# Attention at the batch boundary: two V products of the next batch go in front of the out-projections

## The chip, the cores and the metric

The kernel runs on one core of a Trainium2 chip. The metric is the device time of one execution in microseconds. The kernel before has a median of 1302.09 us over three runs.

## The reference, cut to what matters

The model has two layers, each of an attention part and an expert part. The change is in the second layer's attention part. The first layer's output `x` (4 batches of 512 rows, 256 columns) gives the latents, and the context gives the media rows:

```
xn = layer_norm(ctx, ln_media_w, ln_media_b)        # 4 x 512 x 256
zn = layer_norm(_layernorm(x), ln_lat_w, ln_lat_b)  # 4 x 512 x 256
q  = zn @ Wq                                        # 8 heads of 64
kv_in = concatenate([xn, zn], axis=1)               # 1024 keys per batch
k, v = kv_in @ Wk, kv_in @ Wv
out = softmax(q * scale @ k.T) @ v
x = x + tanh(g_xattn[1]) * (out @ Wout)
```

## The kernel before

Five engines run their own instruction lists, written out by hand, each in program order; semaphores (`wait_ge`, `then_inc`) join them. The program runs the first layer's attention ("retention"), a routing stage, the first experts, then `attention()`, a second routing stage and the second experts, which end the program.

`attention()` loops over four batches `b`. PSUM has eight banks of 512 fp32 columns. Scores use banks 0 and 1 for even steps and 2 and 3 for odd ones. Banks 4 and 5 (`BTA`) take the transposed probabilities, bank 6 (`BO`) the attend product, bank 7 (`BP`) the projections. In a batch:

- The V stage makes `KT` = 8 V products, one per 128 keys. `values(b, c)` is six matmuls of 512 columns (`exact`, L1232), as numbers are split in a high and a low part for exactness: high by high, high by low, low by high, over two chunks of the 256 inputs. The product goes to bank `BTA + c % 3`, that is 4, 5 or 6. ScalarE rounds it to its high half (`values_high`, L1434), then VectorE writes the low half (`values_low`, L1542). A product with `c >= 3` waits for the low half of product `c - 3`, which had its bank. Scores 0 and 1 are made behind products 4 and 6.
- The body has 32 steps (8 heads by 4 blocks of 128 rows). A step's scores (L1290) go through row maximum (VectorE, L1547), exponential (ScalarE, L1441), reciprocal and normalisation (GpSimd, L1675), eight transposes on TensorE (L1299, `turn`), a high half by ScalarE (L1451) and a low half by VectorE (L1560). Every two steps there is one attend product of 16 matmuls (`attend`, L1311). Its two halves are added into `AT`: ScalarE copies the lower rows (`low_rows`, L1459) and VectorE adds (`copy_o`, L1567). K and Q of the next heads, and of the next batch, are projected within the body (`project`), and K and Q are moved by SP's transfers.
- The loop over `t` runs four turns longer than the steps. At `t` = 33 the last transposes are made. At `t` = 34 TensorE waits for the last but one `copy_o` (`o_sb`), makes out-projections 0 and 1 (`out_project`, L1318, 8 matmul instructions each), then the last attend product. Behind the loop it waits for the last `copy_o` and makes out-projections 2 and 3. Out-projection `q` goes to bank `q`. VectorE adds each into `X` (`add_y`, L1573), and the count `y_add` tells of it (it starts at 1).
- The next batch's V stage follows. VectorE's order there is: additions 2 and 3, low half 0, four `bn_stats` over the rows just added (`ln_tiles`, L177), low half 1, and so on. In the last batch seven small operations of the normalisation follow low half 1, a square root on ScalarE follows high half 3, and each of square root and exponential then loads its function table.

The inputs of the next batch's V products (`kv`, `W_att`) are complete by the time the next batch's K and Q are projected (`t` = 28 to 32).

Of the kernel before, what the change touches and what calls it, by code (L numbers as in the profile page):

```python
# [35 lines left out]
ALU = mybir.AluOpType  # L36
# [3 lines left out]
P = 128  # L40
B, S, D = 4, 512, 256
KC = D // P
T = B * S // P
TB = S // P
# [3 lines left out]
H, DH = 8, 64  # L48
INNER = H * DH
KEYS = 2 * S  # L50
KT = KEYS // P
# [73 lines left out]
class Program:  # L125
# [960 lines left out]
    def attention(self):  # L1086
# [10 lines left out]
        nc, ins, X, ps = self.nc, self.ins, self.X, self.ps  # L1097
        W, N4 = self.W_att, self.ctx_n
        STEPS = H * TB
# [8 lines left out]
        BO, BP, BTA = 6, 7, 4  # L1108
        R = S // 2
        with ExitStack() as ctx:  # L1110
            sb = lambda name, shape, dt=F32: ctx.enter_context(nc.sbuf_tensor("p_" + name, shape, dt))
            both = ctx.enter_context(nc.sbuf_tensor("p_Ph", [P, 2, KT, 2 * P], F32R, side="right"))
            kv = sb("kv", [P, 2, KC, KEYS], F32R)
            hold = sb("hold", [P, 2, KC, S], F32R)
            val = sb("val", [P, KC, R])
            Wo = sb("Wo", [P, HP, D])
            V2 = sb("V2", [P, KT, H, P], F32R)
# [8 lines left out]
            AT = sb("AT", [P, HP, S])  # L1126
# [16 lines left out]
            project_at |= {NEXT_AT + 2 * i: PROJ + i for i in range(3)}  # L1143
            made_in = lambda b, t: t in project_at and not (b == B - 1 and project_at[t] >= PROJ)
            score_at = {4: 0, 6: 1}

            round_at = {6: 0, 14: 1, 22: 2, 25: 3}
            round_in = lambda b, t: 4 * (b + 1) + round_at[t] if t in round_at and b < B - 1 else None
# [31 lines left out]
            with nc.Block() as block:  # L1180
# [44 lines left out]
                def _(pe):  # L1225
                    made = {"proj": 0, "round": 0}

                    def exact(out, lhs, rhs):

                        parts = [(i, j, k) for i, j in ((0, 0), (0, 1), (1, 0)) for k in range(KC)]  # L1230
                        for n, (i, j, k) in enumerate(parts):
                            mm = pe.matmul(out, lhs(i, k), rhs(j, k), start=n == 0, stop=n == len(parts) - 1)  # L1232
                        return mm

                    def turn_kv(g):

                        b, r = divmod(g, 4)
                        pe.wait_ge(s_media if r < 2 else s_lat, 4 * b + 2 * (r % 2) + 2)
                        if g >= 4:
                            pe.wait_ge(proj_l, made["proj"] + 1)  # L1240
                            pe.wait_ge(kv_aff, 2 * g)
                        for k in range(KC):
                            for i in range(2):
                                j = 2 * (r % 2) + i
                                src = N4[:, j, :] if r < 2 else lat_n(b, j)
                                mm = pe.transpose(ps[:, round_bank(g), k * R + i * P:k * R + (i + 1) * P],
                                                  src[:, k * P:(k + 1) * P], self.ident)
                        mm.then_inc(kv_turned, 1)
                        made["round"] = g + 1

                    def project(b, m):

                        b, m = b + m // PROJ, m % PROJ
                        p, part = m // 3, m % 3
                        w, a = (WQ, S) if part == 2 else (WK, part * S)
                        if m == 0 and b:
                            pe.wait_ge(s_kv, 32 * b)
                        elif m < 2:
                            pe.wait_ge(kv_low, 4 * b + 2 * m + 2)
                        pe.wait_ge(proj_l, b * PROJ + m + 1)  # L1260
                        if made["round"] > 4:
                            pe.wait_ge(kv_aff, 2 * made["round"])
                        exact(ps[:, BP, :], lambda i, k: W[:, i, w, k, p * P:(p + 1) * P],
                              lambda j, k: kv[:, j, k, a:a + S]).then_inc(proj, 1)
                        made["proj"] = b * PROJ + m + 1

                    def values(b, c):

                        if c >= 3:
                            pe.wait_ge(v_l, b * KT + c - 2)  # L1270
                        exact(ps[:, BTA + c % 3, :], lambda i, k: kv[:, i, k, c * P:(c + 1) * P],
                              lambda j, k: W[:, j, WV, k, :]).then_inc(v_ps, 1)

                    def scores(b, t):
                        h, q = t // TB, t % TB
                        p, j = h // 2, h % 2
                        if t % (2 * TB) == 0:
                            if b == 0 and p == 0:
                                pe.wait_ge(proj_l, 3)
                                pe.wait_ge(s_q_first, 1)  # L1280
                            else:

                                pe.wait_ge(kq_in[p % 2], b * (HP // 2 * KQ) + (p // 2 + p % 2) * KQ)
                        if b == 0 and t == TB:
                            pe.wait_ge(proj_l, 4)
                        if t >= 2:
                            pe.wait_ge(s_exp, b * STEPS + t - 1)
                        for c in range(2):
                            for part in range(2):
                                mm = pe.matmul(ps[:, 2 * (t % 2) + c, :], Q2[p % 2][j][:, part, q * P:(q + 1) * P],  # L1290
                                               K2[p % 2][j][:, c * 512:(c + 1) * 512], start=part == 0, stop=part == 1)
                        mm.then_inc(s_ps, 1)
# [22 lines left out]
                    def out_project(b, q):  # L1315

                        for p in range(HP):
                            mm = pe.matmul(ps[:, q, 0:D], AT[:, p, q * P:(q + 1) * P], Wo[:, p, :],  # L1318
                                           start=p == 0, stop=p == HP - 1)
                        mm.then_inc(y_ps, 1)  # L1320

# [29 lines left out]
                    for c in range(3):  # L1351
                        values(0, c)
# [4 lines left out]
                    fill(FILL[3], 0)  # L1357
                    project(0, 2)
                    for b in range(B):
                        for c in range(3 if b == 0 else 0, KT):  # L1360
                            values(b, c)
                            if c in score_at:
                                if score_at[c] == 0:
                                    pe.wait_ge(y_add, b * TB + 1)
                                scores(b, score_at[c])
                        for t in range(STEPS + 4):
                            if 2 <= t < STEPS:
                                scores(b, t)
                            if made_in(b, t):
                                project(b, project_at[t])  # L1370
                            if round_in(b, t):
                                turn_kv(round_in(b, t))
                            if row_in(b, t) is not None:
                                turn_rows(row_in(b, t))
                            if t == 2:
                                pe.wait_ge(v_l, b * KT + KT)
                            if 2 <= t < STEPS + 2:
                                turn(b, t - 2)
                            if t == STEPS + 2:

                                pe.wait_ge(o_sb, b * DOUBLES + DOUBLES)
                                pe.wait_ge(s_exp, b * STEPS + STEPS - 1)
                                pe.wait_ge(s_wo, 16)
                                out_project(b, 0)
                                out_project(b, 1)
                            if t >= 4 and t % 2 == 0:
                                attend(b, (t - 4) // 2)
                        pe.wait_ge(s_exp, b * STEPS + STEPS)
                        pe.wait_ge(o_sb, b * DOUBLES + DOUBLES + 1)
                        out_project(b, 2)  # L1390
                        out_project(b, 3)

                @block.scalar
                def _(act):
# [37 lines left out]
                    def values_high(b, c):  # L1432
                        act.wait_ge(v_ps, b * KT + c + 1)
                        act.copy(V2[:, c, :, 0:DH],  # L1434
                                 ps[:, BTA + c % 3, :].rearrange("p (h d) -> p h d", d=DH)).then_inc(v_h, 1)

                    def softmax_exp(b, t):
                        act.wait_ge(s_max, b * STEPS + t + 1)
# [33 lines left out]
                    for c in range(3):  # L1472
                        values_high(0, c)
# [28 lines left out]
                def _(e):  # L1502
# [36 lines left out]

                    def values_low(b, c):  # L1540
                        e.wait_ge(v_h, b * KT + c + 1)
                        e.tensor_tensor(V2[:, c, :, DH:P], ps[:, BTA + c % 3, :].rearrange("p (h d) -> p h d", d=DH),  # L1542
                                        V2[:, c, :, 0:DH].bitcast(F32), ALU.subtract).then_inc(v_l, 1)

                    def row_max(b, t):
# [24 lines left out]
                    def add_y(b, q):  # L1570
                        e.wait_ge(y_ps, b * TB + q + 1)
                        x = X[:, b * TB + q, :]
                        e.scalar_tensor_tensor(x, ps[:, q, 0:D], self.tg[:, 1:2], x, ALU.mult, ALU.add).then_inc(y_add, 1)  # L1573

                    e.sem_inc(proj_l, 1)
                    e.sem_inc(s_pl, 2)
# [193 lines left out]
```

## Time and profile before

| | us |
|---|---|
| median of three runs | 1302.09 |
| the three runs | 1300.36, 1302.09, 1302.64 |
| the profiled execution | 1295.03 |
| its span in the profile | 1293.3 |
| TensorE busy in the span | 1208.0 (93%) |
| VectorE busy | 898.8 (69%) |
| ScalarE busy | 759.3 (59%) |
| mean granted TensorE clock | 0.989 |

A busy time is the sum of an engine's instructions. Matmuls are pipelined, so the time between two starts is a better price of one than its listed length. "Idle before" is the time from the end of an engine's work before to the start of the instruction, with the instruction that released it.

### The profile page before, as it was taken

The page shows a single profiled execution, that of the slowest core. Times are in us where ns is not written, and L with a number is a line of the kernel's source. Part 1 is how long each engine was busy: PE and PEld are TensorE (multiplying, and loading weights), DVE is VectorE, ACT ScalarE, POOL GpSimd, SP SyncE. Part 2 cuts the span into 40 slices and gives each one's busy share as a digit, 9 for nine tenths or more (in the row PEclk, how much of TensorE's full clock was granted, in tenths as well). Part 3 has the DMA queues.
Part 4 walks back from the last instruction along what each step waited for, and adds up shares of the span by engine and source line. Part 5 has one row for each costly group of instructions (what it writes and reads, how often), then busy time and mean ns, then how long its engine had stood idle before and what let it go on. Part 6 is the DMA issues. An engine that isn't in the chain of part 4 may idle for free. (4 is left out here: it accounts for less than half of the span.)

```text
span 1293.3 us, 22995 instructions
## 1 busy us (share of the span) xinstructions
PE 1208.0 (93%) x6903; PEld 1020.5 (79%) x6904; DVE 898.8 (69%) x1553; ACT 759.3 (59%) x1434; POOL 552.0 (43%) x513
## 2 busy tenths in 40 slices
PE   6998899999998899999999999999987899999995
PEld 4566588888876788778887888788855899999995
DVE  5675666666636888578867887688756576777763
ACT  3112566666636788468855886577713566666662
POOL 0000233333334667256734584395502455555552
PEclk9999999999999999999999999999999999999998
DMA  8602767666712224222422342144049522222221
GB/s 283 244 1 67 275 234 242 234 239 220 259 62 82 66 66 114 66 66 66 115 66 60 71 99 66 32 92 114 9 156 351 168 38 34 40 33 37 37 37 25
DMA packets 54175, 147.68 MB, mean 114 GB/s; under 512 B 10624, under 2 KB 30848, under 8 KB 45920
## 3 DMA queue, kind: packets, MB, share of 16 engines
q1 hardware_dynamic: 41296, 129.56, 32.5%
q0 software_dynamic: 9792, 16.71, 6.5%
q10 hardware_dynamic: 3024, 0.60, 0.2%
q8 instruction: 37, 0.61, 0.2%
q14 instruction: 26, 0.21, 0.0%
HBM read 97.61 MB, written 14.63 MB: 87 GB/s over the span
## 5 line engine op out<-in xcount | busy, mean ns | idle before, releaser
L1675 POOL TENSOR_TENSOR p_Pr<-p_Pr,p_den 128x1024 f32<-128x1024 f32 x128 | 242.6, 1896 | 229.0 <-DVE p_den L1552 228.9
L820 PE MATMUL ps<-e_Ws,e_xT 128*128 128x342 f32 (+1 forms) x1488 | 306.2, 354 | 2.8 <-DVE e_xT L963 2.8
L820 PEld LDWEIGHTS ps<-e_Ws,e_xT 128*128 128x128 f32 x1488 | 247.2, 190 | 23.5 <-issue 3.6
L1451 ACT CAST p_Ph<-ps 128x512 fp32r<-128x512 f32 x256 | 138.2, 591 | 76.7 <-PE ps L1299 76.1
L1560 DVE TENSOR_TENSOR p_Pl<-ps,p_Ph 128x512 fp32r<-128x512 f32 x256 | 164.0, 682 | 22.8 <-ACT p_Ph L1451 22.4
L1547 DVE TENSOR_REDUCE p_nmax<-ps 128x1 f32<-128x1024 f32 x128 | 154.7, 1208 | 12.7 <-PE ps L1290 12.7
L969 DVE TENSOR_TENSOR e_act<-e_act,ps 128x342 f32<-128x342 f32 (+1 forms) x124 | 71.5, 577 | 117.0 <-PE ps L820 110.6
L1441 ACT ACTIVATE p_Pr<-ps,p_nmax 128x1024 f32<-128x1024 f32 x128 | 144.3, 1127 | 13.9 <-DVE p_nmax L1547 13.5
L1290 PE MATMUL ps<-p_K,p_Q 128*128 128x512 f32 x512 | 144.9, 404 | 3.3 <-DMA p_Q<-p_qHL 3.2
L958 DVE TENSOR_TENSOR e_Ws<-W_all,e_Ws 128x684 fp32r<-128x684 f32 x156 | 132.2, 869 | 16.0 <-ACT e_Ws L892 15.9
L1299 PE MATMUL ps<-const,p_Pr 128*128 128x128 f32 x1024 | 135.6, 275 | 7.2 <-DVE p_Pl L1560 4.1
L1299 PEld LDWEIGHTS ps<-const,p_Pr 128*128 128x128 f32 x1024 | 116.3, 140 | 31.6 <-POOL p_Pr L1675 10.3
L1311 PE MATMUL ps<-p_Ph,p_V 128*128 128x256 f32 x512 | 130.5, 293 | 0.0
L892 ACT CAST e_Ws<-W_all 128x684 fp32r x156 | 115.9, 768 | 19.2 <-SPq L795 19.1
L1311 PE MATMUL ps<-p_Pl,p_V 128*128 128x256 f32 x512 | 125.1, 282 | 0.0
L904 ACT COPY e_aT<-ps 128x256 f32<-128x256 f32 (+1 forms) x124 | 56.2, 453 | 109.0 <-PE ps L858 109.0
L850 PE MATMUL ps<-W_all,e_aT 128*128 (+1 forms) x468 | 114.5, 380 | 4.9 <-DVE e_y L977 4.2
L1015 POOL COPY e_from<-gather_idx 128x1 int32 (+1 forms) x64 | 29.8, 466 | 178.3 <-POOLq L490 163.9
L1018 POOL DMA_INDIRECT e_xin<-normed,e_from x64 | 83.4, 1302 | 51.5 <-POOL e_from L1015 51.5
L1290 PEld LDWEIGHTS ps<-p_K,p_Q 128*128 128x128 f32 x512 | 88.0, 189 | 18.2 <-DMA p_Q<-p_qHL 5.1
L1311 PEld LDWEIGHTS ps<-p_Ph,p_V 128*128 128x128 f32 x512 | 97.6, 191 | 0.9
L1311 PEld LDWEIGHTS ps<-p_Pl,p_V 128*128 128x128 f32 x512 | 97.8, 191 | 0.1
(218 smaller groups left out, 1998.6 us busy)
## 6 DMA issues: line engine op xcount, KB each, us to landing
Z<-in_We SPq DMA_DIRECT2D x24, 1024.0 KB, 5.3
e_W<-in_We SPq DMA_DIRECT2D x22, 1024.0 KB, 5.5
W_all<-in_We SPq DMA_DIRECT2D x8, 2136.0 KB, 14.0
p_K<-p_kHL SPq DMA_DIRECT2D x60, 256.0 KB, 4.4
p_Q<-p_qHL SPq DMA_DIRECT2D x60, 256.0 KB, 4.0
W_down<-in_We SPq DMA_DIRECT2D x1, 8192.0 KB, 24.1
p_kv<-p_hold SPq DMA_DIRECT2D x6, 512.0 KB, 5.6
X<-in_x SPq DMA_DIRECT2D x1, 2048.0 KB, 12.3
```

Of the source, the lines that this page charges most:

```text
L820: mm = pe.matmul(out, lhs(i, k), rhs(j, k), start=start and m == 0, stop=stop and m == len(parts) - 1)
L850: mm = pe.matmul(ps[:, BY, 0:D], aT[j % 2][0:cw, c, :], down(ex, j, c, cw), start=j % 2 == 0 and c == 0, stop=j % 2 == 1 and c == len(cks) ...
L892: act.copy(Ws[j % 2][:, 0, piece], raw(act, ex, j, piece)).then_inc(sem, 1)
L958: e.tensor_tensor(Ws[j % 2][:, 1, piece], raw(e, ex, j, piece), Ws[j % 2][:, 0, piece].bitcast(F32), ALU.subtract).then_inc(sem, 1)
L1290: mm = pe.matmul(ps[:, 2 * (t % 2) + c, :], Q2[p % 2][j][:, part, q * P:(q + 1) * P], K2[p % 2][j][:, c * 512:(c + 1) * 512], start=part = ...
L1299: mm = pe.transpose(ps[:, BTA + g, c * P:(c + 1) * P], Pr[t % 3][:, (4 * g + c) * P:(4 * g + c + 1) * P], self.ident)
L1311: mm = pe.matmul(ps[:, BO, 0:2 * P], V2[:, c, h, :], A[d % 2][:, c, :], start=c == 0 and n == 0, stop=c == KT - 1 and n == 1)
L1441: act.activation(Pr[t % 3][:], self.bank(2 * (t % 2), 2), ACT.Exp, bias=nmax[:, t:t + 1], scale=1.0, accum_out=den[:, t:t + 1]).then_inc(s ...
L1451: act.copy(Ph[(t // 2) % 2][:, 4 * g:4 * g + 4, (t % 2) * P:(t % 2 + 1) * P], ps[:, BTA + g, :].rearrange("p (c q) -> p c q", q=P)).then_i ...
L1547: e.tensor_reduce(nmax[:, t:t + 1], self.bank(2 * (t % 2), 2), AX, ALU.max, negate=True).then_inc(s_max, 1)
L1560: e.tensor_tensor(Pl[(t // 2) % 2][dst], ps[:, BTA + g, :].rearrange("p (c q) -> p c q", q=P), Ph[(t // 2) % 2][dst].bitcast(F32), ALU.sub ...
L1675: pool.tensor_tensor(Pr[t % 3][:], Pr[t % 3][:], den[:, t:t + 1].broadcast_to([P, KEYS]), ALU.mult).then_inc(s_norm, 1)
```

## The change

For batches 1 to 3, V products 0 and 1 are written to banks 2 and 3, products 2 to 7 to their old banks; ScalarE and VectorE read them there. They are issued at the end of the batch before: product 0 in front of TensorE's wait for the last but one `copy_o`, product 1 behind the last attend product, in front of the wait for the last `copy_o`. The V stage of these batches begins with product 2. The wait for the exponential of step 32 (the last) is moved up from behind the loop to `t` = 34, in place of the wait for the one before it. Out-projections 2 and 3 go to banks 0 and 1 and each waits for the addition that empties its bank. The orders of ScalarE, VectorE, GpSimd and SP are the same.

```diff
+            value_bank = lambda b, c: 2 + c if b and c < 2 else BTA + c % 3
...
-                        exact(ps[:, BTA + c % 3, :], lambda i, k: kv[:, i, k, c * P:(c + 1) * P],
+                        exact(ps[:, value_bank(b, c), :], lambda i, k: kv[:, i, k, c * P:(c + 1) * P],
...
-                            mm = pe.matmul(ps[:, q, 0:D], AT[:, p, q * P:(q + 1) * P], Wo[:, p, :],
+                            mm = pe.matmul(ps[:, q % 2, 0:D], AT[:, p, q * P:(q + 1) * P], Wo[:, p, :],
...
-                        for c in range(3 if b == 0 else 0, KT):
+                        for c in range(3 if b == 0 else 2, KT):
                             values(b, c)
...
                             if t == STEPS + 2:
-
+                                pe.wait_ge(s_exp, b * STEPS + STEPS)
+                                if b < B - 1:
+                                    values(b + 1, 0)
                                 pe.wait_ge(o_sb, b * DOUBLES + DOUBLES)
-                                pe.wait_ge(s_exp, b * STEPS + STEPS - 1)
                                 pe.wait_ge(s_wo, 16)
                                 out_project(b, 0)
                                 out_project(b, 1)
                             if t >= 4 and t % 2 == 0:
                                 attend(b, (t - 4) // 2)
-                        pe.wait_ge(s_exp, b * STEPS + STEPS)
+                        if b < B - 1:
+                            values(b + 1, 1)
                         pe.wait_ge(o_sb, b * DOUBLES + DOUBLES + 1)
-                        out_project(b, 2)
-                        out_project(b, 3)
+                        for q in (2, 3):
+                            pe.wait_ge(y_add, b * TB + q)
+                            out_project(b, q)
```

In ScalarE's `values_high` and VectorE's `values_low` the bank becomes `value_bank(b, c)`, and in `add_y` it becomes `q % 2`.

## Rows read from the trace of the kernel before

**Rows 1.** The page: busy time of each engine, share of the span, instructions.

```profile
PE 1208.0 (93%) x6903; PEld 1020.5 (79%) x6904; DVE 898.8 (69%) x1553; ACT 759.3 (59%) x1434; POOL 552.0 (43%) x513
```

**Rows 2.** Windows of attention: start:end, length, busy per engine, granted clock, DMA share.

```profile
532.00:545.00 13.00, 9.99 (x57) 8.78 (x56) 3.64 (x8) 1.74 (x4) 0.00 (x0) 1.00 0.41 93
545.00:552.00 7.00, 7.00 (x33) 5.76 (x32) 4.38 (x9) 2.35 (x4) 0.00 (x0) 1.00 0.00 0
545.00:678.00 133.00, 127.90 (x808) 110.73 (x807) 103.33 (x172) 92.88 (x176) 75.09 (x44) 1.00 0.33 76
580.00:600.00 20.00, 20.00 (x135) 17.93 (x134) 17.14 (x30) 15.86 (x31) 11.06 (x8) 1.00 0.24 53
```

**Rows 3.** TensorE's waits in a batch's body (545 to 667): total, times, longest.

```profile
PE ps L1232 <- DVE p_kHL L1517: 0.7, 1, 0.7
```

**Rows 4.** TensorE's timeline at a batch's end: start, length, instruction, [idle before <-releaser].

```profile
531.82 1.09 PE L1299 MATMUL ps<-const,p_Pr 128*128 128x128 f32 x8
534.92 3.72 PE L1318 MATMUL ps<-p_Wo,p_AT 128*128 128x256 f32 x16 [2.01 <-DVE p_AT L1567]
...
540.16 0.28 PE L1311 MATMUL ps<-p_Ph,p_V 128*128 128x256 f32 x1
540.28 0.28 PE L1311 MATMUL ps<-p_Pl,p_V 128*128 128x256 f32 x1
541.56 3.69 PE L1318 MATMUL ps<-p_Wo,p_AT 128*128 128x256 f32 x16 [1.00 <-DVE p_AT L1567]
544.90 7.20 PE L1232 MATMUL ps<-W_att,p_kv 128*128 128x512 f32 x30
551.93 1.07 PE L1290 MATMUL ps<-p_K,p_Q 128*128 128x512 f32 x4
...
556.46 1.52 PE L1232 MATMUL ps<-W_att,p_kv 128*128 128x512 f32 x6
557.82 1.52 PE L1232 MATMUL ps<-p_kv,W_att 128*128 128x512 f32 x6
...
675.08 3.69 PE L1318 MATMUL ps<-p_Wo,p_AT 128*128 128x256 f32 x16 [1.00 <-DVE p_AT L1567]
```

**Rows 5.** VectorE's timeline there.

```profile
534.46 0.42 DVE L1567 TENSOR_TENSOR p_AT<-ps,p_AT 64x256 f32<-64x256 f32 x1
...
538.68 0.48 DVE L1573 SCALAR_TENSOR_TENSOR X<-ps,tg,X 128x256 f32<-128x256 f32 x1 [1.24 <-PE ps L1318]
...
545.29 0.48 DVE L1573 SCALAR_TENSOR_TENSOR X<-ps,tg,X 128x256 f32<-128x256 f32 x1 [1.24 <-PE ps L1318]
547.29 0.69 DVE L1542 TENSOR_TENSOR p_V<-ps,p_V 128x512 fp32r<-128x512 f32 x1 [1.51 <-ACT p_V L1434]
547.90 1.39 DVE L177 BATCH_NORM_STATS2 stats<-X 128x6 f32<-128x256 f32 x4
549.21 1.52 DVE L1542 TENSOR_TENSOR p_V<-ps,p_V 128x512 fp32r<-128x512 f32 x2
```

**Rows 6.** ScalarE's timeline there.

```profile
528.06 1.13 ACT L1441 ACTIVATE p_Pr<-ps,p_nmax 128x1024 f32<-128x1024 f32 x1
529.07 0.21 ACT L1441 ACTIVATION_READ_ACCUMULATOR p_Pr<-ps,p_nmax 128x1 f32 x1
...
540.59 0.37 ACT L1459 COPY p_AT<-ps 64x256 f32<-64x256 f32 x1 [7.00 <-PE ps L1311]
546.67 0.59 ACT L1434 CAST p_V<-ps 128x512 fp32r<-128x512 f32 x1 [5.71 <-PE ps L1232]
```

**Rows 7.** Timeline of all engines after the third boundary.

```profile
816.83 0.17 DVE L187 TENSOR_TENSOR ln_tmp<-stats 128x12 f32<-128x12 f32 x1
...
818.41 1.28 ACT L210 ACT_TABLE_LOAD   x1
...
822.04 1.28 ACT L1441 ACT_TABLE_LOAD   x1
...
829.37 0.96 PE L1232 MATMUL ps<-p_kv,W_att 128*128 128x512 f32 x3 [2.08 <-DVE p_kHL L1517]
```

More of the change, by code:

```diff
@@ L1434, in values_high @@
                         act.copy(V2[:, c, :, 0:DH],
-                                 ps[:, BTA + c % 3, :].rearrange("p (h d) -> p h d", d=DH)).then_inc(v_h, 1)
+                                 ps[:, value_bank(b, c), :].rearrange("p (h d) -> p h d", d=DH)).then_inc(v_h, 1)
                     def softmax_exp(b, t):
@@ L1541, in values_low @@
                         e.wait_ge(v_h, b * KT + c + 1)
-                        e.tensor_tensor(V2[:, c, :, DH:P], ps[:, BTA + c % 3, :].rearrange("p (h d) -> p h d", d=DH),
+                        e.tensor_tensor(V2[:, c, :, DH:P], ps[:, value_bank(b, c), :].rearrange("p (h d) -> p h d", d=DH),
                                         V2[:, c, :, 0:DH].bitcast(F32), ALU.subtract).then_inc(v_l, 1)
@@ L1572, in add_y @@
                         x = X[:, b * TB + q, :]
-                        e.scalar_tensor_tensor(x, ps[:, q, 0:D], self.tg[:, 1:2], x, ALU.mult, ALU.add).then_inc(y_add, 1)
+                        e.scalar_tensor_tensor(x, ps[:, q % 2, 0:D], self.tg[:, 1:2], x, ALU.mult, ALU.add).then_inc(y_add, 1)
                     e.sem_inc(proj_l, 1)
```

## The prediction

> **What bounds the kernel now.** I read the page first: one core, TensorE busy 93% of the span, VectorE 69%, ScalarE 59% [rows 1]. Then I read the stretches. The attention batches repeat every 133.5 us (675.08 - 541.56 in [rows 4]). Inside a batch TensorE is busy without a break (20.00 of 20.00 us in one stretch, 127.90 of 133.00 in the whole of one batch), while the 13 us at a batch's end hold only 9.99 us of TensorE work, 3.64 of VectorE and 1.74 of ScalarE [rows 2]. The list of waits for the body of the batch gives TensorE three waits, the longest 0.7 us [rows 3]. So in the body TensorE itself sets the pace, and time saved ahead of the body is passed on to the end of the batch. The reader is to look at the timeline of the batch's end. TensorE makes the last eight transposes from 531.82, ending by the model at 532.91, then stands 2.01 us until the output rows of the last but one double step are in `AT`. It makes out-projections 0 and 1 (534.92 to 538.29), the last attend product (to 540.4), stands 1.00 us for the last rows of `AT`, makes out-projections 2 and 3 (541.56 to 544.90), and only then starts the next batch's eight V products [rows 4]. The later boundaries have the same two waits (the one of 1.00 us is shown again at 675.08), and only three of the four batch ends have a next batch.
>
> **The price of a V product.** Six 512-column matmuls, 556.46 to 557.82: 1.36 us. Five of them in a row behind the out-projection take 551.93 - 544.90 = 7.03 us, 0.23 more than 6.80. I put the 0.23 down to the changeover from the out-projection's form to this one, and it stays, as product 2 then stands behind the out-projection [rows 4].
>
> **First product (c = 0) into the 2.01 us wait.** It needs bank 2. The last score in it belongs to step 31, whose exponential began at 528.06 and took 1.13 us with 0.21 behind it [rows 6], so the wait on `s_exp`, raised by one step, is met long before. It can start at 532.91 at the latest and ends its issue 1.36 to 1.59 later, at 534.5. The output rows end at 534.46 + 0.42 = 534.88 [rows 5] and the out-projection starts at 534.92 as before. This product costs nothing; its cover is the 2.01 us wait. Without the cover it would cost its 1.36. What is behind it on TensorE is out-projection 0, and nothing reaches that late. ScalarE and VectorE take the product no earlier than before in their own order: ScalarE's next item is the copy at 540.59.
>
> **Second product (c = 1) into the 1.00 us wait.** The last attend matmul starts at 540.28 and they are 0.12 apart, so the next slot is 540.40 and the product is issued by 541.76. Out-projection 2 then starts near 541.78 instead of 541.56: 0.22 late. The bounds are 0 (if the output rows still decide) and 0.59 (from the modelled end, where only 1.00 us is free: 0.36, and a changeover of 0.23 as above). I take 0.22, as start times are the better measured of the two. The Trainium skill (Perfetto Trace Analysis, the section on the Tensor Engine instruction) says that the profiler estimates a matmul's end rather than observing it. By that I count free time from starts, 1.16 us; by the idle figure of the row it is 1.00 us and the sum below would be 0.4 us smaller over three boundaries.
>
> **The new waits.** Out-projections 2 and 3 go to banks 0 and 1 and wait for the additions of 0 and 1. The second of these ends at 538.68 + 0.48 = 539.16 [rows 5], 2.6 us before either wait is reached. Both cost nothing; the cover is the attend product between them. The remaining queues (SP and POOL) get no new work, no transfer is moved, and no V product uses banks that the next batch's score 0 needs. Score 1 needs banks 2 and 3, and product 6, which stands ahead of it, already waits until product 3 has been split.
>
> **What comes due next: VectorE.** Products from 3 on wait for the low half of product c - 3. VectorE does those in order behind the four additions, and behind low half 0 stand four statistics instructions. Before: low half 0 at 547.29, statistics from 547.90, low half 1 from 549.21 to about 549.90, 2.61 after the start of low half 0; product 4 was ready to go at 544.90 + 0.23 + 4 x 1.36 = 550.57, so nobody waited [rows 5]. After: the fourth addition starts 545.29 - 541.56 = 3.73 behind out-projection 2, so 545.51, and ends at 545.99. ScalarE's high half 0 is long made (free from 540.96, product 0 finished at 534.9) and that of product 1 too (541.76 plus the 0.41 that lie between the last issue slot and ScalarE's start, 546.67 - 544.90 - 1.36, plus 0.59: 542.8). So low half 0 runs 545.99 to 546.68 and low half 1 ends at 545.99 + 2.61 = 548.60. TensorE: out-projections until 541.78 + 3.34 = 545.12, product 2 with its changeover until 546.71, product 3 (low half 0 is there at 546.68) until 548.07. Product 4 waits until 548.60 + 0.04 = 548.64 (0.04 lay between VectorE's end at 534.88 and out-projection 0), a stall of 0.57 that was not there before. Score 0 then starts at 550.00 instead of 551.93. What queues behind that wait is score 0 and the start of the batch. Bounds of the stall: 0, and 1.87 if low half 1 came no earlier than the 549.90 of before.
>
> **The sum for one boundary:** two products taken out of the stretch, 2.72; out-projections late, -0.22; new stall, -0.57; gain 1.93 us.
>
> **The third boundary** has more on VectorE and ScalarE: seven small operations behind low half 1 and two function-table loads, after which TensorE stands 2.08 us at 829.37 [rows 7]. That wait hangs on ScalarE from the second table load (822.04) on. It comes after high half 5, whose product starts right behind score 0 and so moves by the same 1.93. Low half 4 moves less, since the first table load waits for the small operations; by the same arithmetic it may hold up product 6 by half a microsecond, but that goes into the 2.08 wait. So 1.93 here too.
>
> Three boundaries give 5.8 us. The body follows TensorE [rows 3], and what comes after attention is issued when attention has ended, so all of it moves along. The profiled execution has 1295.03 us, of which 1293.3 are span and 1.7 lie around it. It would come to 1289.2. It lies 7.1 under the median of the runs; the same 5.8 taken from 1302.09 give **1296.3**.
>
> **The rivals.**
>
> *No stall (chance 0.13).* VectorE is quick enough, or product 3's own wait gives back what product 4's costs. For it: in the 7 us ahead of score 0 VectorE was busy 4.38 us [rows 2]. Against it: additions, low half and statistics lie back to back in the arithmetic above. Gain 2.50 to 2.72 each, 7.5 to 8.2 in all: 1293.9 to 1294.6.
>
> *The wait for `AT` comes back as a wait for banks (0.10).* Low half 1 comes as late as before, 549.90, because something I take as ready on ScalarE or VectorE is not. Product 4 waits until 549.94, score 0 starts at 551.30, gain 0.63 each, 1.9 in all: 1300.2, within what counts as no change. For it: VectorE takes the additions, halves and statistics strictly in program order, and its order isn't changed. Against it: what low half 1 waited for before was product 1 at 547.8, now issued at 541.76.
>
> *Slower (0.03): TensorE's clock.* The two levels are 1.2 and 2.4 GHz, and the batch ends are the kernel's regular pauses of TensorE in this stage. Were the clock lowered once these are filled, work would take twice its time; the point from which that decides is 1.93 us of work per boundary done at the lower level, which eats the gain. Were 5 us of the work from product 1 to score 0 done at the lower level, 5 - 1.93 = 3.1 us would be lost per boundary, 9.2 in all: 1311.3. Against it: the granted clock is 1.00 both where 9.99 of 13 us are busy and where 20.00 of 20 are [rows 2], so a fuller TensorE has kept the upper level in this very stage.
>
> *The change does nothing (0.02).* The product would have to be held by the same wait that it is moved in front of, as when TensorE waits at 532.9 for the score banks. The exponential of step 31 is over by 529.4 [rows 6]. 1302.1.
>
> **How the numbers follow.** Forecast 0.72, with a range of its own of 1295.0 to 1297.8 (out-projections 0 to 0.59 late; stall 0.3 to 0.9). Reaching down over the no-stall case and up over the nearer half of the bank-wait case, with a microsecond for the spread of the runs (1300.36 to 1302.64), the range is 1293.4 to 1299.6. What a measurement here tells from no change is about 0.2%, 2.6 us. Faster by more: forecast, no stall, and a part of the bank case, 0.88. Within: 0.09. Slower: 0.03.
>
> **What would show it.** In the changed profile each of the first three batch ends should have six matmuls of the V product between the transposes and the out-projection, and the wait for `AT` down from 2.01 to some 0.4; six more between attend and out-projection with no wait left there; out-projection 2 starting 6.86 instead of 6.64 us behind out-projection 0; three V products instead of five ahead of score 0; and a new wait of TensorE on VectorE's low half (L1542) of about 0.6 us ahead of product 4. The distance from out-projection 0 to score 0 should fall from 17.01 to about 15.1 us, and the distance from batch to batch from 133.5 to 131.6. I am wrong if that wait is above 1 us or absent, if out-projection 2 starts more than 0.6 late, or if a wait in the body grows by what was saved.

## The result: faster by 0.57% in the first timing, 0.44 and 0.56% in two more

| | us |
|---|---|
| changed kernel, median of 9 runs | 1292.84 (1288.72 to 1294.32) |
| kernel before, median of 9 runs | 1300.36 (1294.58 to 1302.64) |
| ratio | 0.9943, 95% interval [0.9927, 0.9960] |
| ratio when the same kernel was timed again (e1, e8) | 0.9956 [0.9940, 0.9973] and 0.9944 [0.9922, 0.9966] |

The forecast was 5.8 us less and 1296.3 us, with a range of 1293.4 to 1299.6. The direction is right, and 5.8 us (a ratio of 0.9955) lies within all three intervals, but the median lies 0.6 us below the range. The base had moved: the six further runs of the kernel before pulled its median from 1302.09 to 1300.36.

The profiled execution took 1294.32 us with a span of 1292.6, against 1295.03 and 1293.3 before. That is a gain of 0.7 us only, and the reader should not stop there: one execution of each kernel is compared. TensorE's timeline at the first batch end of the changed kernel, columns as in [rows 4] (lines are one or more further down, L1319 is L1318 of before, L1233 is L1232):

```profile
532.40 1.09 PE L1300 MATMUL ps<-const,p_Pr 128*128 128x128 f32 x8
533.25 1.64 PE L1233 MATMUL ps<-W_att,p_kv 128*128 128x512 f32 x6
535.51 3.72 PE L1319 MATMUL ps<-p_Wo,p_AT 128*128 128x256 f32 x16 [0.62 <-DVE p_AT L1571]
...
540.98 1.55 PE L1233 MATMUL ps<-W_att,p_kv 128*128 128x512 f32 x6
542.37 3.61 PE L1319 MATMUL ps<-p_Wo,p_AT 128*128 128x256 f32 x16
545.63 3.18 PE L1233 MATMUL ps<-W_att,p_kv 128*128 128x512 f32 x12
549.06 1.65 PE L1233 MATMUL ps<-W_att,p_kv 128*128 128x512 f32 x6 [0.25 <-DVE p_V L1546]
550.55 1.07 PE L1291 MATMUL ps<-p_K,p_Q 128*128 128x512 f32 x4
```

Each line answers to one in [rows 4]. The first V product stands at 533.25 in the wait for `AT`, which has 0.62 us left of 2.01. The second stands behind the attend product at 540.98, and no wait is left there. Out-projection 2 starts 542.37 - 535.51 = 6.86 us behind out-projection 0 (6.64 before). Ahead of product 4, at 549.06, is the new wait for a low half. From out-projection 0 to score 0 (L1291) it is 15.04 us; before it was 551.93 - 534.92 = 17.01. The gain of this stretch is 1.97 us, and it is 15.0 us at the other boundaries too. VectorE there, beside [rows 5]:

```profile
539.27 0.48 DVE L1577 SCALAR_TENSOR_TENSOR X<-ps,tg,X 128x256 f32<-128x256 f32 x1 [1.24 <-PE ps L1319]
...
546.02 0.48 DVE L1577 SCALAR_TENSOR_TENSOR X<-ps,tg,X 128x256 f32<-128x256 f32 x1 [1.24 <-PE ps L1319]
546.42 0.68 DVE L1546 TENSOR_TENSOR p_V<-ps,p_V 128x512 fp32r<-128x512 f32 x1
547.02 1.40 DVE L177 BATCH_NORM_STATS2 stats<-X 128x6 f32<-128x256 f32 x4
548.33 1.87 DVE L1546 TENSOR_TENSOR p_V<-ps,p_V 128x512 fp32r<-128x512 f32 x3
```

The fourth addition, low half 0, the statistics and low half 1 lie back to back from 546.02 to 549.0, as the working had it. Low half 1 decides when product 4 may start.

So the change does at the boundary what it should, 5.9 us in three. Why is the profiled execution only 0.7 us shorter? From batch to batch the out-projections of before are 133.53, 133.52 and 136.88 us apart. Those of the changed kernel are 131.58, 133.13 and 136.24: the first interval has the whole gain, the other two have 0.4 and 0.6 us of it. Together they lose 2.9 us. Another 2.3 are lost outside these intervals: the first out-projection starts 0.6 us later (535.51 against 534.92), and from the last batch end to the end of the span it is 1.7 us longer; the clock there is 0.98 and 0.97 against 0.99 and 0.98. The waits of TensorE in the second batch's body of the changed kernel (total, times, longest) say why for the second:

```profile
PE ps L1291 <- DMA p_Q<-p_qHL: 2.6, 2, 1.5
```

In the kernel before this was 0.7 us, once. It is gone again in the next profile of the same kernel (0.7). For the third interval the windows of TensorE show a clock of 0.61 for 3 us behind the wait of 2.08 us for K in the last batch:

```profile
826.00:829.00 3.00, 3.00 (x13) 2.52 (x12) 0.81 (x1) 0.30 (x1) 2.87 (x2) 0.61 0.02 5
```

The row behind that wait, and the same one in a profile of the kernel before (e12):

```profile
825.67 2.13 PE L1233 MATMUL ps<-p_kv,W_att 128*128 128x512 f32 x6 [2.08 <-DVE p_kHL L1521]
...
831.73 1.66 PE L1232 MATMUL ps<-p_kv,W_att 128*128 128x512 f32 x6 [2.08 <-DVE p_kHL L1517]
```

To the next wait (transposes that wait for GpSimd) it is 8.88 us from here in the changed kernel and 7.61 to 7.62 in the profiles of before, so this fall cost 1.27 us. The prediction had no term for such falls.

### The profile page after: what moved, and what is told of

Same layout as the page of the kernel before. It is cut to its first block and busy times, and to the rows that moved or that the text cites. A ratio compares the mean times of both kernels' runs of the same rounds, so it can differ in the third digit from the quotient of the medians.

```text
span 1292.6 us, 22995 instructions
## 1 busy us (share of the span) xinstructions
PE 1211.3 (94%) x6903; PEld 1026.5 (79%) x6904; DVE 899.1 (70%) x1553; ACT 759.9 (59%) x1434; POOL 549.1 (42%) x513
## 5 line engine op out<-in xcount | busy, mean ns | idle before, releaser
L820 PEld LDWEIGHTS ps<-e_Ws,e_xT 128*128 128x128 f32 x1488 | 249.9, 192 | 23.7 <-issue 3.3
L1291 PE MATMUL ps<-p_K,p_Q 128*128 128x512 f32 x512 | 145.9, 407 | 4.4 <-DMA p_Q<-p_qHL 4.3
L1291 PEld LDWEIGHTS ps<-p_K,p_Q 128*128 128x128 f32 x512 | 88.9, 191 | 19.3 <-DMA p_Q<-p_qHL 6.2
```

Of the source, the lines that this page charges most:

```text
L820: mm = pe.matmul(out, lhs(i, k), rhs(j, k), start=start and m == 0, stop=stop and m == len(parts) - 1)
```

## The experiments

All are compared with runs of the kernel before on the same chip. "Filled" is a wait that has matmuls in it.

**e1, e8: the changed kernel again.**

> The changed kernel once more, unaltered. Theory A (the mechanism as predicted, sized by the trace at 1.97 us per boundary): 0.45% faster, 5.9 us, and all of the miss is the level and spread of the executions; the distance from out-projection 0 to score 0 is 15.04 us at all three boundaries again. Theory B (the change is worth the 7.5 us that the first timing gave, so some 1.6 us come from a place that the boundary doesn't show): 0.57% faster again. The profile of the changed kernel had a body of batch 2 that was 1.57 us longer, with 2.6 us of waiting for the Q transfer instead of 0.7. Under A that is a matter of the single execution and will be elsewhere or gone in this profile; if it belongs to the change it is there again.

> The changed kernel a third time, for the size alone. Theory A says 0.45% faster (5.9 us) plus what falls of the clock at the unfilled batch ends cost on average: three falls behind eighteen unfilled waits of about 2 us in the nine profiles so far, 1.7 us each, so some 0.8 us for three boundaries: 0.45 to 0.52%. Theory B, 0.57% or more.

Measured: 0.9956 [0.9940, 0.9973], median 1291.83 us against 1297.61, and 0.9944 [0.9922, 0.9966], 1292.36 against 1298.43. The profile of e1 gives 15.05 us from out-projection 0 to score 0 (548.47 - 533.42), and its batch intervals are 131.50, 131.60 and 136.12. The waiting for Q is back to 0.7 us; the last interval again has the fall behind the wait for K, and so has the profile of e8: 1.11 and 0.94 us, counted as above. So all three profiles of the changed kernel have it, and none of the four of the kernel before (before, e5, e11, e12). The mean granted clock of the 13 runs of e1 and e8 is 0.9852, against 0.9848 in the 35 runs of the kernel before beside them: no difference beyond the spread (0.0015 either way). The first and third timings are nearer to theory B's 0.57%, the second to A's 0.45%; no interval excludes either.

**e2: the first product only.** From the change:

```diff
-            value_bank = lambda b, c: 2 + c if b and c < 2 else BTA + c % 3
+            value_bank = lambda b, c: 2 if b and c < 1 else BTA + c % 3
-                        for c in range(3 if b == 0 else 2, KT):
+                        for c in range(3 if b == 0 else 1, KT):
-                        if b < B - 1:
-                            values(b + 1, 1)
```

> Only V product 0 is moved, into the wait of 2.01 us; product 1 stands behind the out-projections. Theory A: out-projection 2 starts 6.64 us behind out-projection 0 as before, no wait for a low half at product 4 (ready at 549.2 against a low half at 548.4 on the clock of before), score 0 is 1.36 us earlier: 15.65 us behind out-projection 0; 4.1 us, 0.31% faster. Theory B: one product carries about half of 7.5, 3.7 us, plus what the place outside gives; the trace distance would be below 15.4.

Measured: 0.9970 [0.9949, 0.9991], and 549.40 - 533.83 = 15.57 us from out-projection 0 to score 0, with no wait for a low half. One product in the 2.01 us wait is worth 1.44 us a boundary.

**e3: one product, in the second wait only.** As e2, but `values(b + 1, 0)` stands where `values(b + 1, 1)` stood, and nothing is in front of the first out-projection.

> Only one V product (0) is moved, into the wait of 1.00 us behind the last attend product; the other stands behind the out-projections. Theory A: out-projection 2 is 0.22 us late, score 0 1.14 us earlier, 15.87 us behind out-projection 0; 3.4 us, 0.26% faster. The two single gains then add to 7.5 us, more than the 5.9 of both, and the difference is the new wait for low half 1. Theory B: the single gains add to what both give together.

Measured: 0.9987 [0.9970, 1.0005], half of what was expected but with it inside the interval. At the first boundary the distance is 548.08 - 532.34 = 15.74 us, a gain of 1.27. The two single gains are 2.71 together, both products give 1.97, and the difference of 0.74 is what theory A puts down to the wait for low half 1; e4 tests it. But at the second boundary, whose 2 us wait is unfilled in this kernel, the out-projections look like this:

```profile
664.69 5.38 PE L1319 MATMUL ps<-p_Wo,p_AT 128*128 128x256 f32 x16 [2.06 <-issue]
```

Sixteen matmul instructions took 5.38 us instead of 3.7, and that boundary gave nothing (682.11 - 664.69 = 17.42 us from out-projection 0 to score 0). Theory C was formed here.

**e4: the changed kernel without two needless waits.**

```diff
-                        if c >= 3:
+                        if c >= (5 if b else 3):
                             pe.wait_ge(v_l, b * KT + c - 2)
```

> The changed kernel without the waits of V products 3 and 4 in batches 1 to 3 for low halves 0 and 1; their banks 4 and 5 were emptied before, as the last attend product waited for that. Theory A: the 0.48 us that TensorE stood ahead of product 4 go, score 0 is 14.55 us behind out-projection 0, 1.4 us less over three boundaries than the changed kernel: 7.3 us, 0.56% faster than the kernel before. Rival: the wait only moves on to product 5, which waits for low half 2 behind the statistics; then the distance from score 0 to score 1 (3.62 us) grows by up to 0.5 and the time stays that of the changed kernel.

Measured: 0.9940 [0.9922, 0.9959]. Products 2 to 4 run through (x18, no idle), and score 0 is 549.62 - 535.22 = 14.40 us behind out-projection 0:

```profile
535.22 3.72 PE L1319 MATMUL ps<-p_Wo,p_AT 128*128 128x256 f32 x16 [0.61 <-DVE p_AT L1571]
...
540.68 1.55 PE L1233 MATMUL ps<-W_att,p_kv 128*128 128x512 f32 x6
542.07 3.62 PE L1319 MATMUL ps<-p_Wo,p_AT 128*128 128x256 f32 x16
545.34 4.44 PE L1233 MATMUL ps<-W_att,p_kv 128*128 128x512 f32 x18
549.62 1.07 PE L1291 MATMUL ps<-p_K,p_Q 128*128 128x512 f32 x4
```

The waits of the changed kernel cost 15.04 - 14.40 = 0.64 us at the first two boundaries. There the wait doesn't move on to product 5 (score 0 to score 1 is 3.63 us against 3.62). In batch 3 it does, by 0.6 us (4.21 against 3.65), behind the seven small operations: the rival of this expectation. The wait for K of that batch stays at 2.08 us, and the product behind it starts 822.45 - 797.07 = 25.38 us behind out-projection 0, against 825.67 - 800.22 = 25.45 in the changed kernel. So the third boundary gains 0.1 us by e4 and not 0.64. The batch intervals are 130.91, 130.94 and 134.95.

**e5: the kernel before against itself.**

> The kernel before against itself, to tell what a comparison of two identical programs gives here: ratio 1.000 within 0.2%, medians that may differ by 1 to 3 us between sets of runs. Theory A says the miss of the prediction is that its base was the median of three runs, 1302.09; the two later sets of runs of the same kernel gave 1300.36 and 1297.61. Theory C (the clock): single executions differ by the places where the granted clock falls to 0.5 for a while. The profile before had no such place within attention, the profile of the change had three, another of the change one, and the run with only the second product moved had one at the second boundary, where out-projections 0 and 1 took 5.38 instead of 3.7 us behind the unfilled wait of 2.06 us. Under C this profile of the unfilled kernel may show such a fall behind an unfilled wait.

Measured: 1.0008 [0.9997, 1.0018]; medians 1297.91 and 1297.53. The medians of the kernel before in the four sets timed beside others are 1300.36, 1297.61, 1297.53 and 1298.43 (9, 24, 21 and 11 runs). The prediction's base of 1302.09 lies above all of them. The profile had 1294.47 us, no fall in attention, and intervals of 133.46, 133.46 and 136.94.

**e6: the waits filled with dummy work.** In the change, `fill(6, 2)` and `fill(6, 3)` in place of the two V products, which stand behind the out-projections as before.

> The same two places hold six dummy matmuls of the same shape each, into banks 2 and 3 that nobody reads; all eight V products stand behind the out-projections as before, out-projections go to two banks. Leaves nothing out of the computation. Theory A: nothing is saved, out-projection 2 is 0.22 us late three times, score 0 17.2 us behind out-projection 0: 0.7 us slower than before, 0.05%, no change that can be measured. Theory C: if the falls of the clock at the batch ends cost time on average, filling the waits gives something by itself, up to 1.7 us for each boundary that would have had one: 1 to 3 us faster than before, and no boundary with a clock below 1.00.

Measured: 0.9997 [0.9985, 1.0009]. From out-projection 0 to score 0 it is 552.00 - 534.89 = 17.11 us, the loss of 0.1 us that the late out-projection makes. A small gain by the clock and none are both inside the interval: undecided by time. The granted clock of the runs tells more: its mean is 0.9872 in the 11 runs of e6 and 0.9856 in the 32 runs of the kernel before in the same set, a difference of 0.0015 with 0.0012 either way. An estimate from the row of e11 below: 3.4 us at 0.51 lower the mean of a span of 1294 us by 0.0013, so the difference is about one such fall an execution. The profile had no fall at the three filled boundaries, but one at the last batch's end, whose wait of 2.06 us this kernel leaves unfilled (out-projections 5.38 us).

**e7, e9: e4 with the exponential's table loaded early in the last batch.**

```diff
                                 self.ln_sqrt(act, slice(0, ROWS))
+                            if b == B - 1 and c == 4:
+                                act.activation(den[:, STEPS - 1:STEPS], self.tg[:, 0:1], ACT.Exp)
```

> The changed kernel without the two needless bank waits, and with one more instruction: in the last batch ScalarE makes a one-column exponential behind high half 4, so that its function table is loaded in idle time instead of ahead of exponential 0. Theory A: gain of the bank waits 1.4 us as before, and in the last batch the wait of 2.08 us for a low half of K (L1517 of before) shrinks by about 1.1 us to 1.0: 8.4 us, 0.65% faster than the kernel before. Rival: exponential 0 then waits for row maximum 0 and that in turn for the small operations on VectorE, and the 2.08 us stay. The shorter wait also leaves less room for a fall of the clock behind it.

> The kernel with bank waits removed and the early function table once more: the trace gave 7.1 us for the first part and 1.3 us less wait in the last batch, 8.4 to 8.7 us in all, but the timing 0.91%, 11.8 us. Theory A: this was in part luck with the executions, and 0.65 to 0.75% comes here. Rival: the wait of 0.77 us in place of 2.08 also ends the falls of the clock behind it (seen in three of eight profiles that had the long wait, 1.2 to 1.4 us each), and another 0.5 us or so is real: 0.7 to 0.8%.

Measured: 0.9909 [0.9895, 0.9923], 1285.77 us, and 0.9914 [0.9892, 0.9935], 1287.56 us: the fastest so far. ScalarE's timeline in e7 (start, length) shows the load moved into free time and the real exponential without one:

```profile
812.22 1.28 ACT L210 ACT_TABLE_LOAD   x1
813.52 0.21 ACT L210 ACTIVATE std<-ln_tmp 128x12 f32<-128x12 f32 x1
813.64 0.57 ACT L1438 CAST p_V<-ps 128x512 fp32r<-128x512 f32 x1
814.22 1.28 ACT L1488 ACT_TABLE_LOAD   x1
815.52 0.20 ACT L1488 ACTIVATE p_den<-tg 128x1 f32<-128x1 f32 x1
815.82 0.59 ACT L1438 CAST p_V<-ps 128x512 fp32r<-128x512 f32 x1
816.44 1.12 ACT L1445 ACTIVATE p_Pr<-ps,p_nmax 128x1024 f32<-128x1024 f32 x1
```

In [rows 7] the load at 822.04 stood right ahead of exponential 0. TensorE's wait for K behind it is 0.77 us in place of 2.08:

```profile
822.47 1.66 PE L1233 MATMUL ps<-p_kv,W_att 128*128 128x512 f32 x6 [0.77 <-DVE p_kHL L1523]
```

A load takes 1.28 us by the row, and 1.3 us of the wait went. The Trainium skill (ScalarE: Activation LUTs, "What ACT_TABLE_LOAD costs") gives about 1283 ns for the load and 1380 ns for a drain, 2.66 us together for every switch to a different set of functions, and by that sum the whole wait would have gone. The rows agree with the load and show no drain: what stands before and behind a load is within 0.02 us of it. By the batch intervals the gain of the order of work is 403.93 - 396.80 = 7.1 us in e4 and 134.95 - 133.56 = 1.4 more in e7, 8.5 us; timed were 11.8 and 10.9. Both are larger than the 0.65% and the 0.65 to 0.8% that were expected.

**e10: e9 with the last batch's wait filled too.** One more line, `else: fill(6, 2)`, behind the first V product.

> The same kernel with six dummy matmuls ahead of the first out-projection of the last batch too, where TensorE stands 2.06 us and where two of six profiles since had out-projections at half clock (5.38 us instead of 3.7). By the order of work alone this saves nothing: 0.0 us. By the clock theory it saves 1.7 us in the executions that had the fall, 0.3 to 0.8 us on average, below what the timing tells; the profile must show 3.7 us for the out-projections.

Measured: 0.9903 [0.9880, 0.9925], 1286.42 us. The out-projections took 3.72 us; in e7, e8 and e9, which left that wait open, they took 5.38. The time is not distinguishable from e9's.

**e11, e12: two more profiles of the kernel before.**

> One more profile of the kernel before, to see a typical execution. Its two profiles so far were of executions of 1295.03 and 1294.47 us, some 3 to 5 us under its medians, and had no fall of the clock within attention. Clock theory: an execution of 1297 us or more shows falls to half clock within attention, among them behind the unfilled waits of 2 us at the batch ends (out-projections 5.4 instead of 3.7 us). Rival: such an execution is longer evenly, or by transfers.

> The same once more: falls of the clock and waits for transfers account for what it has over 1294.5 us, each fall 1.2 to 1.7 us.

Measured: 1300.66 and 1297.16 us. TensorE's timeline in e11, the out-projections of the first and third batch ends:

```profile
534.13 5.30 PE L1318 MATMUL ps<-p_Wo,p_AT 128*128 128x256 f32 x16 [2.01 <-DVE p_AT L1567]
...
542.34 3.69 PE L1318 MATMUL ps<-p_Wo,p_AT 128*128 128x256 f32 x16 [1.00 <-DVE p_AT L1567]
...
805.75 5.41 PE L1318 MATMUL ps<-p_Wo,p_AT 128*128 128x256 f32 x16 [2.01 <-DVE p_AT L1567]
```

and the windows over the first (clock is the number behind the busy times):

```profile
534.00:537.40 3.40, 3.27 (x8) 2.65 (x9) 0.07 (x1) 0.00 (x0) 0.00 (x0) 0.51 0.90 211
```

The out-projections ran at 0.51, the lower of the two levels, from 534.0 to 537.4. Out-projection 2 starts 542.34 - 534.13 = 8.21 us behind out-projection 0 instead of 6.64: this fall costs 1.57 us. The other four in the argument (e11 twice more, e12, e3) cost 1.68 to 1.70 us by the same count. e11 has it at all three of these boundaries (5.30, 5.41 and 5.41 us) and a longer wait for Q as well (2.5 us in place of 0.7). Its out-projections are 410.13 us apart from first to last batch end, against 403.93 in the profile of before. Of the 6.2 more, three falls make 5.0 and the Q transfer 1.8, which is 0.6 too much; what took that up wasn't looked into. e12 has one fall (5.41 us at the first boundary) and 405.64.

## Why the prediction missed

The measured median lies 3.5 us below the forecast. Half of that, 1.73 us, is the base (1302.09 against 1300.36). The other half is the difference of the two medians, 7.5 us in place of 5.8; two more timings gave 5.8 and 6.1, so this half isn't clear of the noise.

*Right, by its own steps.* TensorE sets the pace of the body. Product 0 costs nothing. Product 1 makes out-projection 2 late by 0.22 us, as forecast. The new waits for the additions cost nothing. The stall ahead of product 4 exists: 0.57 was forecast. The row at 549.06 has 0.25 us from the modelled end (0.39 long) of a matmul whose next slot would come 0.23 behind its start, so TensorE stood 0.41 us; product 4 then took 1.49 us to score 0 instead of 1.36, and e4 takes 0.64 out in all at this boundary. The gain of a boundary was forecast at 1.93 and is 1.97. The third gives as much, also behind the wait for K: the product there starts 825.67 - 800.22 = 25.45 us behind out-projection 0, and 829.37 - 801.97 = 27.40 before. Alone the two products are worth 1.44 us (e2, expected 1.36) and 1.27 us (e3, expected 1.14).

*Wrong, the step on the clock; its worth in time is not shown.* Under "Slower" the prediction said that the granted clock is 1.00 both where TensorE is 9.99 of 13 us busy and where it is busy throughout. It priced only a loss from filling the waits and put a gain at nothing. That row was of one execution. In the five profiles of kernels that leave the first wait of the three boundaries unfilled (before, e5, e3, e11, e12) the out-projections behind it ran at half clock at 0, 0, 1, 3 and 1 of three boundaries: 5 of 15. In the nine that fill it (the changed kernel, e1, e2, e4, e6 to e10) it was 0 of 27. Boundaries of one execution are not independent; by executions it is three of five against none of nine. At 1.66 us a fall (the mean of the five), three boundaries have 3 x 5/15 x 1.66 = 1.7 us of it on average, as an estimate. Against this stand the falls behind the wait for K, in all three profiles of the changed kernel and in none of four of the kernel before, 1.1 us on average. The estimate for the change is then 5.9 + 1.7 - 1.1 = 6.5 us, where the three timings gave 7.5, 5.8 and 6.1. Whether the change brings the falls behind the wait for K is open: e3 has one as well, e2, e4 and e6 with the same wait have none. The Trainium skill (TensorE: Matmul & The Clock Gate, "HAM oscillation — how this bites in real kernels") has the mechanism: a wait between groups of matmuls lets the clock gate fall back, and the next group starts at the lower level. The profiles agree that this happens, with 5.4 in place of 3.7 us behind waits of 2.01 us, and add that the same wait has a fall in some executions and none in others.

*Wrong, the base.* The step "the same 5.8 taken from 1302.09", with one microsecond for the spread, took the median of three runs as it stood. The kernel before was 1297.53 to 1300.36 in the later sets; 5.8 us less than 1300.36 is 1294.6, and the range moved down by the same 1.7 us, 1291.7 to 1297.9, holds the measured 1292.84. This term alone explains that the time fell outside the range. The hint was there: the profiled execution of 1295.03 us lay 7.1 us under that median. An execution without falls in attention was taken for the usual one: the profiles with 1295.03 and 1294.47 us have none at a batch end, those with 1300.66 and 1297.16 have three and one.

*The rivals.* "No stall", at 7.5 to 8.2 us, has the time but not the mechanism, as the wait at 549.06 shows; that the first timing gave its 7.5 us is chance, as two more gave 5.8 and 6.1. Only in e4 did the stall go, and at two boundaries of three. The wait for banks stayed at a third of its bound. The change acts as it says. "Slower" did not come at the boundaries; falls of the clock came behind waits that are left open.

*What stays open.* The timings don't separate 5.9, 6.5 and 7.6 us; e6, which should isolate the clock (1.7 us less the 0.3 that its late out-projections cost), gave 0.4 us faster with 1.6 either way. The counts of falls and the granted clock of e6 (0.9872 against 0.9856) speak for the effect, its size in time isn't shown. That e7, e9 and e10 are 11 to 12 us faster fits in part: the order of work gives 8.5 and fewer falls at the boundaries 1.7, and one to two microseconds are unexplained. The wait for K, at 0.77 us in these three, had no fall, but the kernel before had none behind its 2.08 us either, so nothing can be counted for that. Why the Q transfer landed 0.8 to 1 us later in some executions wasn't looked into.

## What to carry to other kernels

Count the waits of TensorE that are close to 2 us, even where a profile shows full clock behind them: work moved into one saves its own time and, by the counts here, the chance of a slow restart. Look then at the waits that are left, where the clock may fall instead. Before a small gain is promised, compare the profiled execution with the median, since a profile far below it is that of a lucky execution. And after work is moved, look at the waits that guard its old place; here two of them guarded banks that were free, and they cost 0.64 us at two of the three boundaries.

## What the runs showed of the hardware that was not expected

Behind the same wait of 2.01 us, in the same kernel, TensorE's clock was at 1.00 in some executions and at half in others (e11: 0.51 from 534.0 to 537.4), and sixteen out-projection matmuls took 3.72 or 5.30 to 5.41 us. One fall cost 1.57 to 1.70 us. With six matmuls in the wait, which left 0.6 us of it, no fall was seen in 27 cases. Behind the wait for K of 2.08 us the clock fell in four of eleven profiles, and in all three of the changed kernel. A function-table load on ScalarE took 1.28 us wherever it stood.
